# A recommendation model (DLRM) on one core: VectorE computes the gather's table rows at other points of a pair

### Which function is being tuned?

```python
h = jax.nn.relu(dense_x @ bw1 + bb1)            # 13 -> 256
x_bottom = jax.nn.relu(h @ bw2 + bb2)           # 256 -> 128
sparse_embs = emb_tables[field_idx, sparse_x]   # 26 rows of 128
combined = jnp.concatenate([x_bottom[:, None, :], sparse_embs], axis=1)
interactions = jnp.einsum('bfd,bgd->bfg', combined, combined)
rows, cols = np.triu_indices(N_FIELDS, k=1)
x_final = jnp.concatenate([x_bottom, interactions[:, rows, cols]], axis=-1)
t = jax.nn.relu(x_final @ tw1 + tb1)            # 479 -> 128
t = jax.nn.relu(t @ tw2 + tb2)                  # 128 -> 64
return jax.nn.sigmoid(t @ tw3 + tb3)
```

### What does the change do?

In every pair but the first, VectorE computes the odd block's table rows first of all, before the previous odd block's second chunk of product copies. In every pair but the last it computes those of the next even block between the two copy chunks of the even block. Both are now preceded by a wait on `s_trans`, the count of transposed chunks, so that VectorE does not overwrite a `rows` buffer whose gathers are still open. On TensorE the products of the first odd block's second chunk now wait for the copies that empty their bank (`False` in place of `second`).

```diff
             def pair(i, first=False, last=False):
                 if not first:
+                    dve.wait_ge(s_trans, NT * (2 * i))
+                    dve.nop(nofuse=True)
+                    table_rows(2 * i + 1, 1)
                     products_kept(2 * i - 1, 1, 1)
                     relu1(i - 1)
                 bottom_relu(i)
                 if not first:
-                    table_rows(2 * i + 1, 1)
                     relu2(i - 1)
                 products_kept(2 * i, 0, 0)
+                if not last:
+                    dve.wait_ge(s_trans, NT * (2 * i + 1))
+                    dve.nop(nofuse=True)
+                    table_rows(2 * i + 2, 0)
                 products_kept(2 * i, 0, 1)
-                if not last:
-                    table_rows(2 * i + 2, 0)
                 if last:
                     for m in range(len(p_last)):
                         last_kept(m)
...
                 transposes(2 * i, 0, 0, i, first)
                 if not first:
-                    products(2 * i - 1, 1, 1, second)
+                    products(2 * i - 1, 1, 1, False)
                 transposes(2 * i, 0, 1, i, first)
```

### What does the profiler show before the change?

How to read it: one execution, slowest core, us unless ns; L and a number is a source line. 1 busy time by engine, 2 the same in 40 slices (tenths; PEclk the granted TensorE clock), 3 DMA queues, 4 the chain that set the end, 5 groups by cost and what they waited for, 6 DMA issues and landing times.

```text
span 575.2 us, 10846 instructions
## 1 busy us (share of the span) xinstructions
PE 397.9 (69%) x1888; PEld 322.8 (56%) x1888; DVE 294.1 (51%) x1215; ACT 90.0 (16%) x382; POOL 379.2 (66%) x407
## 2 busy tenths in 40 slices
PE   2677668676776767577686686766767677685866
PEld 1557457565654555466474574646655465564755
DVE  2354653645554546644555545555454556545464
ACT  1111111111111111111111111111111111111134
POOL 6774775757757675775757757677575766767570
PEclk9999667775686767858566675766857677776576
DMA  5221221212212121121212212122121221212110
GB/s 109 54 58 40 53 54 43 59 41 58 53 41 57 45 57 49 48 58 40 58 41 52 57 40 54 47 52 59 38 55 39 53 59 43 59 43 53 42 51 6
DMA packets 19512, 29.02 MB, mean 50 GB/s; under 512 B 10703, under 2 KB 12880, under 8 KB 19425
## 3 DMA queue, kind: packets, MB, share of 16 engines
q0 software_dynamic: 12832, 26.31, 18.0%
q1 hardware_dynamic: 4926, 1.62, 1.3%
q10 hardware_dynamic: 1680, 0.43, 0.3%
HBM read 28.31 MB, written 0.01 MB: 49 GB/s over the span
## 4 chain that ended last, share of the span: by engine, by line
POOL 35%; PE 21%; issue 19%; DVE 14%; DMA 9%; ACT 1%; POOLq 1%; DVEq 0%
POOL gathered L265 35%; DVE dots L416 12%; PE top_bank L544 9%; DMA gathered<-in_emb,rows 9%; PE p_wide L510 8%; PE bottom_bank L475 2%; PE t_bank L495 1%; ACT dots L289 1%; DVE rows L369 1%; DVE clipped L366 1%; DVE wrap L364 1%; DVE vecs L397 0%; PE p_wide L527 0%; POOLq L271 0%; POOLq L78 0%
## 5 line engine op out<-in xcount | busy, mean ns | idle before, releaser
L265 POOL DMA_INDIRECT gathered<-in_emb,rows x401 | 378.5, 944 | 180.5 <-issue 117.5
L416 DVE COPY dots<-p_wide 26x56 f32<-26x56 f32 x992 | 242.3, 244 | 192.2 <-PE p_wide L510 179.4
L495 PE MATMUL t_bank<-ident,gathered 128*128 128x128 f32 x401 | 130.7, 394 | 139.5 <-DMA gathered<-in_emb,rows 137.3
L510 PE MATMUL p_wide<-vecs 128*128 128x104 f32 x992 | 179.0, 355 | 0.0
L495 PEld LDWEIGHTS t_bank<-ident,gathered 128*128 128x128 f32 x401 | 71.1, 189 | 191.1 <-DMA gathered<-in_emb,rows 166.9
L510 PEld LDWEIGHTS p_wide<-vecs 128*128 128x128 f32 x992 | 169.0, 265 | 4.8 <-issue 3.8
L281 ACT COPY vecs<-t_bank 128x494 f32<-128x494 f32 (+4 forms) x323 | 76.9, 303 | 475.5 <-PE t_bank L495 423.0
L544 PE MATMUL top_bank<-dots,tw_pair 128*128 128x128 f32 x224 | 52.5, 425 | 29.5 <-DVE dots L416 28.1
L544 PEld LDWEIGHTS top_bank<-dots,tw_pair 128*128 128x128 f32 x224 | 47.8, 323 | 35.0 <-DVE dots L416 33.4
L403 DVE TENSOR_SCALAR top<-top_bank,square_sb 128x128 f32<-128x128 f32 x16 | 5.6, 350 | 54.3 <-PE top_bank L544 54.3
L468 PE MATMUL bottom_bank<-first_sb 13*128 (+1 forms) x64 | 16.4, 396 | 4.2 <-DMA first_sb<-in_first 4.2
(11 more groups left out here) (27 smaller groups left out, 59.3 us busy)
## 6 DMA issues: line engine op xcount, KB each, us to landing
direct<-in_emb SPq DMA_DIRECT2D x1080, 0.5 KB
direct<-in_emb ACTq DMA_DIRECT2D x840, 0.5 KB
gathered<-in_emb,rows POOLq DMA_INDIRECT x401, 2.6
tw_pair<-in_pair_weights SPq DMA_DIRECT2D x1, 448.0 KB, 4.6
direct_at<-direct_byte SPq DMA_DIRECT2D x15, 0.5 KB, 3.6
square_sb<-in_square SPq DMA_DIRECT2D x1, 227.5 KB, 3.0
index_sb<-in_index SPq DMA_DIRECT2D x1, 195.0 KB, 3.1
first_sb<-in_first SPq DMA_DIRECT2D x1, 117.0 KB
```

The costliest lines, as they stand in the source:

```text
L265: nc.gpsimd.indirect_dma_start(gathered[:, par, k, :], None, table, bass.IndirectOffsetOnAxis(rows[:, par, k:k + 1], 0)).then_inc(s_gather ...
L416: last = nc.vector.tensor_copy(to, at)
L495: last = nc.tensor.transpose(t_bank[c % 2][:, (k - k0) * P:(k - k0 + 1) * P], at, ident[:])
L510: last = nc.tensor.matmul(p_wide[m][:, cols:cols + QUADS * FIELDS], four.rearrange("p j f -> p (j f)"), four[:, :, 1:VECS], start=True, st ...
```

### How long did it take before?

| | |
|---|---|
| time, median of 3 | 580.49 us (575.4 to 581.21) |
| the profiled execution: its time, its span | 576.99 us, 575.2 us |
| busy: PE, DVE, ACT, POOL | 397.9, 294.1, 90.0, 379.2 us |
| mean granted TensorE clock | 0.718 |
| chain that ended last | POOL 35%, PE 21%, issue 19%, DVE 14%, DMA 9% |

### Did it help?

New time over old: 0.9012, so faster.

| | before | after |
|---|---|---|
| time, median of 10 | 579.45 us (575.4 to 581.46) | 522.19 us (521.42 to 523.05) |
| ratio after/before | | 0.9012, 95% interval 0.8991 to 0.9034 |
| span of the profiled execution | 575.2 us | 519.4 us |
| busy: PE, DVE, ACT, POOL | 397.9, 294.1, 90.0, 379.2 us | 360.8, 297.8, 89.4, 379.2 us |
| mean granted TensorE clock | 0.718 | 0.772 |

The account below looks back on a forecast made before the run. The prediction took GpSimd's gathers to bound the kernel, 31.2 us of each 34.8 us pair, the rest one gap. Removing 3.7 us from each of 15 gaps saves 55 us: 580 - 55 = 525 us, range 518 to 541.

Parts of the forecast that it names:

- 15 gaps of 3.7 us: GpSimd's waits before odd blocks' gathers: 15 gaps of about 4.0 us each shrink to the usual 0.3 us, saving 55 us.
- The gathers as the limit: GpSimd's queue: 25 gathers a pair, one every 1.25 us, fill 31.2 us and stay the limit after the change.
- The even block's rows: VectorE's rows for the even block: behind the second copy chunk they would come at 314, gathers wanting them near 312.
- The readiness of the rows: After the change: odd rows ready near 290, over 6 us early; even rows near 306.3, wanted near 312.
- The term that was mis-sized: TensorE and VectorE chain of a pair, without waits for gathers: about 27 us, so below the gathers' 31.2 us.
- The other side: Row operations hold up the copies layer 1 waits for: about 0.7 us a pair lost, 590 us; slower chance 0.02.

### Why was the prediction right?

The forecast was 525 us (518 to 541), from 580 by 15 gaps of 3.7 us. Measured were 522.19 us, from 579.45.

**The main cause.** GpSimd's gathers for an odd block had to wait in each pair for three tiny VectorE operations on row numbers, whose inputs were there from the start, but which stood in program order behind product copies, layer 1 and the bottom layer. These waits, 3.0 to 5.1 us in each of 15 pairs, were 60.3 of the 63.0 us that GpSimd waited for rows; in the changed kernel waits for rows are 3.9 us. GpSimd's total idle time fell from 180.5 to 124.2 us and its last gather starts 56.3 us earlier, with the span 55.8 us shorter. With the odd rows moved alone the kernel took 528.64 us, a ratio of 0.917 to the kernel before; with the even rows moved alone it took 577.44 us, a ratio of 1.0066, no gain.

**The gathers as the limit, point by point.** The forecast took 25 gathers at 1.25 us, 31.2 us a pair, as what remains. That held: the changed kernel's gathers are about 1.25 us apart (idle 0.30 us before nearly all of the 401), and 25 of them take 31.22 us. ScalarE fetches 56 single rows a pair in batches of eight DMAs; with one DMA of eight fixed table rows in place of each batch, which leaves out the looked-up rows, the time stayed at 522.1 us. With these light fetches and one gather less a pair, whose rows are left out too, the kernel took 504.42 us: 17.7 us for 15 gathers, 1.18 us each. According to the Trainium skill (DMA: Bandwidth & Descriptors, section "SWDGE vs HWDGE vs iDMA"), a DMA issued from GpSimd has its descriptors computed by software on GpSimd itself, while ScalarE's and SyncE's are made in hardware. The trace does not show who makes the descriptors. It shows the cost of issuing: a gather of 128 rows occupies GpSimd for 0.94 us, and a DMA of one row occupies ScalarE's queue for 0.21 us, with the next 0.30 us after it.

**The even block's rows.** The forecast said that from their old place they would have come at 314, for gathers due at 312, and held GpSimd. The sign held: left in place while the odd rows moved, they cost 6.5 us (528.64 against 522.19), although moved alone they brought nothing. The size read from a single pair did not: they were late in nine of 15 pairs and by 0.1 to 1.4 us, not by 2 us in each.

**The readiness of the rows.** The forecast had over 6 us to spare for the odd rows and nearly 6 for the even ones. In the pair looked at they are written at 265.36 for a gather at 270.98, and at 282.46 for one at 285.96: 5.6 and 3.5 us. Over the 15 pairs the odd rows end 5.2 to 7.7 us ahead of their first gather and the even rows 2.3 to 7.4 us; where a gather waited for its rows in the kernel before, it started 0.85 to 0.87 us behind them. The signs were right; the slack of the even rows was smaller than said. How early is early enough was tried: with the odd rows behind the copies but ahead of layer 1's ReLU the kernel took 525.71 us, so that all but about 3.5 us of the gain comes from getting them out from behind layer 1 and the bottom layer.

**The term that was mis-sized.** The forecast estimated the rest of a pair, the chain through TensorE and VectorE, at about 27 us, 4 below the gathers. It is about 31.0: with one gather less a pair and all else as in the changed kernel, the kernel took 519.54 us and not the 503.5 us that the gathers alone would give, and its waits recurred every 31.0 us on average. The estimate named TensorE and VectorE and gave no time to ScalarE. ScalarE's batches of eight DMA issues take 2.6 to 3.1 us each; its copies of the transposes stand behind them, and behind these the products. With the batches made cheap the same kernel took 504.42 us, which puts the rest of the chain at 30.0 us or less; that it is 27 is shown by no run. That the time came out right in spite of this was luck: 31.0 is only some tenths under 31.22, not 4. By an estimate, a chain 1 us longer would have cost 15 x 0.8, about 12 us of the gain.

**The other side.** The way to a slower kernel was that the row operations delay the copies that layer 1 waits for. In the pair looked at, VectorE idles 1.50 us waiting for TensorE between the rows and these copies, so the odd block's operations fell into time that was free there. The even block's did not: they put the next copies off by about 0.65 us in the same pair. With the gathers as the limit, no wait of GpSimd came of it.

**Left open.** The kernels were measured in three sets, in which the kernel before took 575.98 to 579.45 us, so differences of about 3 us between kernels of different sets are uncertain. The granted TensorE clock rose from 0.718 to 0.772, and PE's busy time fell from 397.9 to 360.8 us. The time does not hang on it here: with the light row fetches the clock was 0.714 and the kernel took the same 522 us. Why the clock differs was not tried. Nor was it tried what makes the chain's pace vary from pair to pair (30.7 to 32.7 us).

### What carries over to other kernels?

When an engine that feeds the critical queue waits for a small operation, look at what that operation itself depends on and not at what stands ahead of it in program order; if its inputs are old, the whole wait is order, and can be taken out. Before forecasting the gain, sum up the next limit over every engine's queue, DMA issues included: here it lay some tenths of a us a pair below the first, so leaving out one gather a pair brought 2.7 of 18.7 us. And do not multiply one pair's slack by the number of pairs when two loops run at their own pace: of two estimates made so, 538 to 544 us for the even rows left in place and 545 us for the odd rows one step later, the runs gave 528.64 and 525.71 us.

### What was unexpected of the hardware?

DMA issues on ScalarE's queue hold up its compute as well. A batch of eight single-row DMAs takes 2.6 to 3.1 us of its queue. In the kernel with one gather less a pair, a copy behind such a batch starts 3.1 us after the last copy ended, and 2.0 us after the transposes that it reads (317.93 to 319.89). Seven batches a pair come to about 19 us in which ScalarE is not "busy" in the profile's sense (in the changed kernel 89.4 us, 17% of the span). An engine with a low busy share was thus part of the second limit.
